# Output projection of a local attention layer: twelve rounded products of high and low parts instead of four plain F32 products

## Chip, cores and metric

The kernel runs on one core of a Trainium2 chip. The metric is the device time of one execution in microseconds.

## What is computed

An adaptive layer norm wraps two blocks: a causal attention with rotary positions, and then two layers of local attention with a gated feed-forward. The input is two sequences of 2048 tokens with 256 channels. The change is in the second block, in the step `x + o @ wo` of each of its two layers:

```python
def _layer(x, wqkv, qs, ksc, wo, lg, lb, w1, b1, w2, b2):
    h = shift_token(x)
    q, k, v = to_heads(split(h @ wqkv, 3))          # 8 heads of 64
    q = l2norm(q) * qs; k = l2norm(k) * ksc
    q, k = rotary_xpos(q, k)
    o = local_attention(q, k, v)                    # windows of 128 tokens: own and previous window, causal
    x = x + o.reshape(b, n, 512) @ wo               # 512 x 256
    ... layer norm, up projection, gate, down projection, residual
```

## The kernel before

The 4096 tokens are 32 tiles of 128 tokens. `setup_phase`, `qkv_phase` and `attention_phase` do the first block; then, for each of two layers, `local_attention_phase` runs over the 32 tiles and `feed_forward_phase` over eight groups of four tiles. Each phase is a block in which every engine has an instruction order of its own, written out by hand, and semaphores link them.

In `local_attention_phase` the engines share the work of a tile like this. TensorE turns the input, makes keys, queries and values (`make_product`, three products of high and low parts for each half of the 256 channels), turns keys and queries, makes the scores of four heads at a time on top of a mask product (`scores`, half 0 and half 1, both in the same two banks `s_ps`), turns the probabilities, weighs the values (`weigh`, into the one bank `o_ps`) and makes the output projection (`project`). VectorE rotates (`make_rotated`), takes row maxima and their bias (`maxima`), normalises (`normalise`) and adds the residual (`residual`). ScalarE takes the exponentials and copies banks into SBUF (`copy_output` for `o_ps`). GpSimd adds the two rotated parts and inverts the norms. SP loads the tiles, ACT's queue the up weights, GpSimd's queue the masks.

The order is skewed over tiles. During tile t, TensorE does the first scores of t, weighs heads of t - 1, projects t - 2, does the second scores of t, weighs the rest of t - 1, and makes values for t + 1, queries and keys for t + 2 and the turned input for t + 3. VectorE's tile starts with the first maxima of t and ends with the rotations of queries and keys of t + 2.

The semaphores that matter here: `scores` waits on `p_done` until ScalarE has read the scores before; `copy_output(t)` waits for the last weighing of t and raises `o_done`; `weigh(t, 0)` waits until `o_done` tells that the bank's last content was copied; `project(t)` waits for `o_done` of t and raises `y_ready`, for which the residual waits.

The projection of a tile is four plain F32 products, one for each 128 of the 512 rows of `wo`:

```python
for x in range(KIN):
    last = pe.matmul(in_ps[:, 1, 0:C], o_t[:, x, :], wo[:, x, :], start=x == 0, stop=x == KIN - 1)
```

The high and low parts of all large weights, `wo`'s too, are already made during the first attention and stored in `weight_parts` in DRAM; the local attention takes `wo` from the input instead. In the trace the names carry the prefix `local_` and lose their numbers: `o_t2` is `local_o_t`, `o_ps2` is `local_o_ps`. F32R, the rounded format, shows as f32 on TensorE and as fp32r where VectorE or ScalarE writes it.

Of the kernel before, what the change touches and what calls it, by code (L numbers as in the profile page):

```python
# [8 lines left out]
F32 = mybir.dt.float32  # L9
# [6 lines left out]
P = 128  # L16
# [51 lines left out]
class Shared:  # L68


    def __init__(self, nc, ctx):
# [11 lines left out]
        self.rstd2, self.centre2, self.offset2 = sb("rstd2", [P, 2, GT]), sb("centre2", [P, 2, GT]), sb("offset2", [P, 2, GT])  # L83
        self.mask_n, self.mask_t = sb("mask_n", [P, P], BF16), sb("mask_t", [P, P], BF16)

# [1232 lines left out]
class LayerWeights:  # L1318
# [3 lines left out]
    def __init__(self, nc, ctx):  # L1322
        sb, _, _ = allocators(nc, ctx, ctx)
        self.w = sb("w_local", [P, 2, CC, 3 * INNER], F32R)
        self.wo = sb("wo_local", [P, KIN, C])

        self.table, self.scale = sb("table", [P, 4, NT, LD]), sb("qk_scale", [P, 4, LD])
        self.w1 = sb("w1", [P, 2, CC, UP], F32R)
        self.b1, self.b2 = sb("b1", [P, 2, HC]), sb("b2", [P, 1, C])
        self.lg, self.lb = sb("lg", [P, CC]), sb("lb", [P, CC])  # L1330
# [17 lines left out]
    def load_output(self, eng, S, io, layer):  # L1348
        first, q = layer * PER_LAYER, S.local
        eng.dma_start(self.wo[:, :, :].rearrange("p k n -> p (k n)"), io["pieces"][ds(first + WO_PIECE, 1), :, 0:KIN * C].rearrange("o p n -> p (o n)")).then_inc(q["wo"], 16)  # L1350

# [111 lines left out]
def local_attention_phase(nc, S, W, io, layer, stage):  # L1463

    with ExitStack() as ctx:
        sb, ps, sem = allocators(nc, ctx, S.sems, f"local{layer}_")
        w, wo, table, scale = W.w, W.wo, W.table, W.scale
        mask_even = sb("mask_even", [P, NT // 2, 2 * P], BF16)
        mask_odd = sb("mask_odd", [P, 1, 2 * P], BF16)
        h = S.h_local  # L1470
# [11 lines left out]
        pt = sb("pt", [P, 2, 4, P])  # L1482
        o_t = sb("o_t2", [P, PAIRS, P])

# [27 lines left out]
        with nc.Block() as block:  # L1512

            @block.sync
            def _(sp):
# [3 lines left out]
                def pair(i):  # L1519
# [4 lines left out]
                    if layer == 0:  # L1524
                        sp.wait_ge(S.x1_out, 16 * i)
                        send_x1(i)

                if layer == 0:
                    send_x1(0)
# [15 lines left out]
            def _(pe):  # L1545
# [51 lines left out]
                def scores(t, p, half):  # L1597

                    pe.wait_ge(q["p_done"], 4 * at(t) + 2 * half + P0 + START)
                    mask = mask_odd[:, :, :] if p else mask_even[:, ds(t // 2 % (NT // 2), 1), :]  # L1600
                    for a in range(2):
# [24 lines left out]
                def weigh(t, x):  # L1626
                    if x == 0:
                        pe.wait_ge(q["v_done"], at(t) + 1 + START)
                        pe.wait_ge(q["o_done"], at(t) + START)
                    pe.wait_ge(q["pt_done"], 4 * at(t) + x + 1 + START)  # L1630
                    for s in range(2):
                        for a in range(2):
                            last = pe.matmul(o_ps[a * LD:(a + 1) * LD, x * P:(x + 1) * P], v[:, s, (2 * x + a) * LD:(2 * x + a + 1) * LD],
                                             pt[:, x % 2, 2 * a + s, :], start=s == 0, stop=s == 1)
                    last.then_inc(q["pv_done"], 1)

                def project(t, more):

                    if more:
                        pe.wait_ge(q["sq_done"], at(t) + 4 + START)  # L1640
                    pe.wait_ge(q["y_read"], at(t) + START)
                    pe.wait_ge(q["o_done"], at(t) + 1 + START)
                    for x in range(KIN):
                        last = pe.matmul(in_ps[:, 1, 0:C], o_t[:, x, :], wo[:, x, :], start=x == 0, stop=x == KIN - 1)
                    last.then_inc(q["y_ready"], 1)
# [40 lines left out]
                make_values(0, 0)  # L1686
                pe.wait_ge(q["wo"], 16 * (layer + 1) + START)
                pe.wait_ge(S.masks_in, 32 * (layer + 1))
# [17 lines left out]
            def _(act):  # L1706
# [39 lines left out]
                def copy_output(t):  # L1746
                    act.wait_ge(q["pv_done"], 4 * at(t) + 4 + P0 + START)
                    act.wait_ge(q["y_ready"], at(t) + START)
                    act.activation(o_t[:, :, :].rearrange("p x n -> p (x n)"), o_ps[:, :], ACT.Copy).then_inc(q["o_done"], 1)

# [49 lines left out]
            def _(dve):  # L1800
# [46 lines left out]
                def normalise(t, x):  # L1847
# [5 lines left out]
                    last.then_inc(q["pn_done"], 1)  # L1853

                def residual(t):
                    dve.wait_ge(q["y_ready"], at(t) + 1 + START)
# [3 lines left out]
                def tile(t, p, more, first=True):  # L1860
                    begins, second = first and t == 0, first and t == 1
                    maxima(t, p, 0)
                    if more:
# [12 lines left out]
                    if not more:  # L1876
                        ahead.norm(dve, G0, 0)
                    maxima(t, p, 1)
                    if more:
                        make_keys(t + 1, 1 - p)  # L1880
# [29 lines left out]
                tiles(dve, tile)  # L1910
                residual(LAST - 1)
                ahead.low(dve, G0)
                residual(LAST)
# [297 lines left out]
def host_arrays(x):  # L2211
# [50 lines left out]
    own, before, none = later, np.ascontiguousarray(np.where(np.arange(P)[None, :] < np.arange(P)[:, None], NEG, 0.0)), np.full((P, P), NEG)  # L2262
    even = np.stack([np.concatenate([own, before if m else none], 1) for m in range(NT // 2)])
    a["mask_even"], a["mask_odd"] = even.astype(np.float32), np.concatenate([before, own], 1)[None].astype(np.float32)
# [14 lines left out]
```

## Time and profile before

| | |
|---|---|
| three runs | 2611.13, 2598.22, 2603.07 us |
| median | 2603.07 us |
| profiled execution | 2600.93 us |
| its span | 2599.3 us |
| PE, matmuls | 2412.2 us busy (93%), 13944 |
| PEld, weight loads | 1519.1 us (58%), 13944 |
| DVE | 2042.5 us (79%), 4213 |
| ACT | 1583.3 us (61%), 3493 |
| POOL | 878.4 us (34%), 922 |
| mean granted clock | 0.967 of 2.4 GHz |

Busy times are shares of the span. PE is TensorE's matmuls, PEld its weight loads, which run beside them; DVE is VectorE, ACT ScalarE, POOL GpSimd, SP the engine that only issues transfers. The ends of matmuls are modelled, so a matmul's last part overlaps the next one's first. The idle time that a row shows before an instruction comes with what released it.

### The profile page before, as it was taken

Reading aid. Unit: us, or ns where it says so; the run is one execution under the profiler, and the core shown is the slowest. Engines: PE = TensorE matmul, PEld = TensorE weight load, DVE = VectorE, ACT = ScalarE, POOL = GpSimd, SP = SyncE. Lnnn points to the kernel's source line nnn. Section 1 sums busy time; section 2 is a strip of 40 time slices with the busy share of each in tenths; the row PEclk is TensorE's granted clock in tenths of the full one; section 3 lists DMA queues with packets and bytes.
Section 4 is the critical chain, followed back from the end, with each engine's and each line's share of the span. In section 5 each row is a group of like instructions: output and inputs, shape, how many; then the busy total and the mean of one; then the engine's idle time right before and its main releaser. Section 6 shows DMA issues by size and latency. Waiting matters only on the chain. (4 is left out here: it accounts for less than half of the span.)

```text
span 2599.3 us, 45967 instructions
## 1 busy us (share of the span) xinstructions
PE 2412.2 (93%) x13944; PEld 1519.1 (58%) x13944; DVE 2042.5 (79%) x4213; ACT 1583.3 (61%) x3493; POOL 878.4 (34%) x922
## 2 busy tenths in 40 slices
PE   6676999999999999997999999999979999999998
PEld 3333444444444444354777777778757777777786
DVE  5888999999999999877777777556567777776665
ACT  3442777777777777744767676534346666665442
POOL 2222445544445544455343434100033333431000
PEclk8786999999999999998999999999989999999999
DMA  3344354456454555542000000300020000001211
GB/s 128 122 125 147 103 132 128 133 147 151 117 138 125 140 149 138 172 147 78 18 21 18 17 19 23 127 27 20 0 67 9 9 9 9 9 18 44 70 51 41
DMA packets 124205, 204.42 MB, mean 79 GB/s; under 512 B 22208, under 2 KB 71424, under 8 KB 120736
## 3 DMA queue, kind: packets, MB, share of 16 engines
q1 hardware_dynamic: 113184, 175.76, 23.8%
q0 software_dynamic: 8656, 21.21, 2.9%
q10 hardware_dynamic: 2240, 5.96, 0.6%
q8 instruction: 58, 0.95, 0.2%
q14 instruction: 67, 0.55, 0.1%
HBM read 124.85 MB, written 54.13 MB: 69 GB/s over the span
## 5 line engine op out<-in xcount | busy, mean ns | idle before, releaser
L1153 ACT ACTIVATE probs<-st_ps 128x512 f32<-128x512 f32 (+3 forms) x640 | 340.1, 531 | 235.3 <-PE o_ps L1097 107.1
L1210 DVE SCALAR_TENSOR_TENSOR geo_x<-geo_rows,kp_t 128x512 f32<-128x512 f32 (+3 forms) x576 | 436.3, 799 | 24.3 <-ACT probs L1157 23.1
L1187 DVE TENSOR_REDUCE chunk_max<-a_ps 128x1 f32<-128x512 f32 (+3 forms) x640 | 361.6, 600 | 22.9 <-PE a_ps L1065 16.0
L1157 ACT ACTIVATE probs<-geo_x 128x512 f32<-128x512 f32 (+3 forms) x640 | 359.5, 562 | 0.7 <-POOL geo_x L1002 0.6
L1561 PE MATMUL local_in_ps<-w_local,local_ht 128*128 128x512 f32 x1152 | 317.2, 414 | 4.2 <-DVE local_ht L1803 4.2
L1737 ACT ACTIVATE local_probs<-local_s_ps,local_bias,local_inv 128x256 f32<-128x256 f32 x512 | 284.5, 569 | 34.2 <-DVE local_bias L1845 34.2
L2043 PE MATMUL ff_ag_ps<-ff_ht_parts,w 128*128 128x512 f32 (+1 forms) x1056 | 255.9, 400 | 13.9 <-DVE ff_gate L2115 10.6
L1097 PE MATMUL o_ps<-probs,vx_first 128*33 128x512 f32 (+3 forms) x1280 | 256.8, 535 | 0.0
L1097 PE MATMUL o_ps<-probs,vx_ 128*33 128x512 f32 (+3 forms) x1280 | 256.5, 534 | 0.0
L2043 PEld LDWEIGHTS ff_ag_ps<-ff_ht_parts,w 128*128 128x128 f32 (+1 forms) x1056 | 196.4, 188 | 68.6 <-DVE ff_gate L2115 19.2
L1561 PEld LDWEIGHTS local_in_ps<-w_local,local_ht 128*128 128x128 f32 x1152 | 206.8, 192 | 41.4 <-issue 2.8
L1925 POOL TENSOR_TENSOR local_qk_nat<-local_rot_c,local_rot_s 128x512 f32<-128x512 f32 x64 | 83.3, 1302 | 425.4 <-DVE local_rot_s L1815 425.4
L1931 POOL TENSOR_TENSOR local_inv<-local_norm,half 128x16 f32<-128x16 f32 x64 | 187.1, 2923 | 111.6 <-DVE local_norm L1830 111.6
L1841 DVE TENSOR_REDUCE local_top<-local_s_ps 128x4 f32<-128x1024 f32 x128 | 156.7, 1224 | 45.6 <-PE local_s_ps L1609 42.4
L1852 DVE TENSOR_SCALAR local_probs<-local_probs,local_rden 128x256 f32<-128x256 f32 x512 | 160.2, 355 | 9.4 <-DVE local_rden L1849 0.3
L2056 PE MATMUL ff_y_ps<-ff_w,ff_act_t 128*128 128x256 f32 x1152 | 151.6, 288 | 14.5 <-DVE ff_act_t L2121 13.9
L1849 DVE RECIPROCAL local_rden<-local_den 128x2 f32<-128x2 f32 x256 | 42.5, 166 | 145.0 <-ACT local_probs L1737 142.4
L2056 PEld LDWEIGHTS ff_y_ps<-ff_w,ff_act_t 128*128 128x128 f32 x1152 | 142.5, 193 | 21.2 <-DVE ff_act_t L2121 21.0
L1744 ACT ACTIVATE local_pt<-local_pt_ps 128x512 f32<-128x512 f32 x256 | 146.5, 604 | 11.3 <-PE local_pt_ps L1623 8.3
L2082 ACT ACTIVATE ff_gate<-ff_ag_ps,b 128x512 f32<-128x512 f32 x96 | 66.0, 688 | 138.4 <-PE ff_ag_ps L2043 87.1
L1609 PE MATMUL local_s_ps<-local_k_t,local_q_t 64*128 64x256 f32 x1024 | 148.0, 408 | 1.3 <-ACT local_q_t L1731 1.3
L1065 PE MATMUL a_ps<-k_first,q_first 96*128 96x512 f32 (+2 forms) x320 | 122.5, 436 | 23.4 <-PEq L278 14.8
(203 smaller groups left out, 4509.5 us busy)
## 6 DMA issues: line engine op xcount, KB each, us to landing
geo_rows<-geo SPq DMA_DIRECT2D x64, 512.0 KB, 7.5
piece_lo<-in_pieces POOLq DMA_DIRECT2D x15, 768.0 KB, 5.2
weight_parts<-piece_hi SPq DMA_DIRECT2D x15, 768.0 KB, 3.4
weight_parts<-piece_lo SPq DMA_DIRECT2D x15, 768.0 KB, 6.1
raw<-out_t SPq DMA_DIRECT2D x128, 64.0 KB
shares_in<-shares SPq DMA_DIRECT2D x64, 128.0 KB, 4.7
q_first<-q_parts SPq DMA_DIRECT2D x24, 256.0 KB, 4.0
k_first<-k_parts SPq DMA_DIRECT2D x24, 256.0 KB, 6.2
```

Source lines behind the costliest of these rows:

```text
L1097: ins = pe.matmul(o_ps[kind * HALF:kind * HALF + VW, g % 2, off:GTOK], vx[s][:, j, :], probs[:, i % PSLOTS, kind, off:GTOK], start=j == 0, ...
L1153: act.activation(probs[:, s % PSLOTS, 0, off:GTOK], st_ps[:, (b * NB + s) % STBANKS, off:GTOK], ACT.Exp).then_inc(q["st_used"], 1)
L1157: act.activation(probs[:, s % PSLOTS, 1, off:GTOK], geo_x[:, s % GSLOTS, off:GTOK], ACT.Exp).then_inc(q["probs_ready"], 1)
L1187: dve.reduce_max(chunk_max[:, it, c:c + 1], a_ps[:, n % ABANKS, 0:width], AX.X).then_inc(q["a_used"], 1)
L1210: dve.scalar_tensor_tensor(out[:, off:GTOK], geo[:, 1, at], kp_t[:, j, ds(b, 1)].rearrange("p o -> p o"), geo[:, 0, at], ALU.add, ALU.mult ...
L1561: last = pe.matmul(in_ps[:, j, :], ht[:, p, a, k, :], w[:, b, k, j * INNER:(j + 1) * INNER], start=i == 0, stop=i == len(steps) - 1)
L1737: last = act.activation(probs[:, hd, :], s_ps[:, a, x % 2 * 2 * P:(x % 2 + 1) * 2 * P], ACT.Exp, bias=bias[:, hd:hd + 1], scale=inv[:, p, ...
L1841: dve.tensor_reduce(top[:, hs].rearrange("p (x a) -> p x a", x=2), s_ps[:, :, :].rearrange("p a (x n) -> p x a n", x=2), AX.X, ALU.max).th ...
L1852: last = dve.tensor_scalar(probs[:, hd, :], probs[:, hd, :], rden[:, hd:hd + 1], None, ALU.mult)
L1931: pool.tensor_tensor(inv[:, p, :], norm2[:, :], S.half[:, :], ALU.pow).then_inc(q["inv_done"], 1)
L2043: last = pe.matmul(ag_ps[0:rows, x % 2, half, :], w1[:, a, k, c0:c0 + rows], ht_parts[:, b, k, :], start=i == 0, stop=i == len(steps) - 1)
L2056: last = pe.matmul(y_ps[:, t, :], act_t[:, a, x, t * P:(t + 1) * P], w2[:, b, x, :], start=(x, i) == (0, 0), stop=x == HC - 1 and i == len ...
```

## The change

The projection becomes twelve products in the rounded format: for each of the four row blocks, high part of o by high part of `wo`, high by low, low by high. ScalarE's copy of `o_ps` now writes the high part in the rounded format; VectorE subtracts it from `o_ps` to make the low part (`low_output`), and raises `o_done` a second time, so that weighing and projection wait for both. `low_output(t - 2)` stands first in VectorE's tile t, except near the end of a layer: that of the last tile but one follows the second maxima of the last tile, and that of the last tile follows the last residual but one. The high part of `wo` is loaded where `wo` was, from `weight_parts`; the low part is loaded by SP at the start of each layer's attention, ahead of the other transfers there. To make room, the even masks shrink from eight to two and lie where the scales of queries and keys were, and the odd mask is the pair of masks of the first attention.

```diff
+        self.masks = sb("masks", [P, 2 * P], BF16)
+        self.mask_n, self.mask_t = self.masks[:, 0:P], self.masks[:, P:2 * P]
...
-        self.wo = sb("wo_local", [P, KIN, C])
+        self.wo = sb("wo_local", [P, KIN, C], F32R)
...
     def load_output(self, eng, S, io, layer):
-        first, q = layer * PER_LAYER, S.local
-        eng.dma_start(self.wo[:, :, :].rearrange("p k n -> p (k n)"), io["pieces"][ds(first + WO_PIECE, 1), :, 0:KIN * C].rearrange("o p n -> p (o n)")).then_inc(q["wo"], 16)
+        self.load_output_part(eng, S, self.wo, layer, 0)
+
+    def load_output_part(self, eng, S, dst, layer, part):
+        source = S.pieces[part, ds(layer * PER_LAYER + WO_PIECE, 1), :, 0:KIN * C]
+        eng.dma_start(dst[:, :, :].rearrange("p k n -> p (k n)").bitcast(F32), source.rearrange("o p n -> p (o n)")).then_inc(S.local["wo"], 16)
...
-        mask_even = sb("mask_even", [P, NT // 2, 2 * P], BF16)
-        mask_odd = sb("mask_odd", [P, 1, 2 * P], BF16)
+        mask_even = W.scale[:, :, :].rearrange("p k d -> p (k d)").bitcast(BF16).rearrange("p (m n) -> p m n", m=2)
+        mask_odd = S.masks[:, :].unsqueeze(1)
...
-        o_t = sb("o_t2", [P, PAIRS, P])
+        o_parts = sb("o_parts", [P, 2, PAIRS, P], F32R)
+        wo_low = sb("wo_low", [P, KIN, C], F32R)
...
+                W.load_output_part(sp, S, wo_low, layer, 1)
                 if layer == 0:
                     send_x1(0)
...
-                    mask = mask_odd[:, :, :] if p else mask_even[:, ds(t // 2 % (NT // 2), 1), :]
+                    mask = mask_odd[:, :, :] if p else mask_even[:, ds((t // 2 % (NT // 2) + NT // 2 - 1) // (NT // 2), 1), :]
...
                 def weigh(t, x):
...
-                        pe.wait_ge(q["o_done"], at(t) + START)
+                        pe.wait_ge(q["o_done"], 2 * at(t) + START)
...
-                    pe.wait_ge(q["o_done"], at(t) + 1 + START)
-                    for x in range(KIN):
-                        last = pe.matmul(in_ps[:, 1, 0:C], o_t[:, x, :], wo[:, x, :], start=x == 0, stop=x == KIN - 1)
+                    pe.wait_ge(q["o_done"], 2 * at(t) + 2 + START)
+                    terms = [(x, o_part, weight) for x in range(KIN) for o_part, weight in ((0, wo), (0, wo_low), (1, wo))]
+                    for i, (x, o_part, weight) in enumerate(terms):
+                        last = pe.matmul(in_ps[:, 1, 0:C], o_parts[:, o_part, x, :], weight[:, x, :], start=i == 0, stop=i == len(terms) - 1)
...
-                pe.wait_ge(q["wo"], 16 * (layer + 1) + START)
+                pe.wait_ge(q["wo"], 32 * (layer + 1) + START)
...
-                    act.activation(o_t[:, :, :].rearrange("p x n -> p (x n)"), o_ps[:, :], ACT.Copy).then_inc(q["o_done"], 1)
+                    act.activation(o_parts[:, 0, :, :].rearrange("p x n -> p (x n)"), o_ps[:, :], ACT.Copy).then_inc(q["o_done"], 1)
...
+                def low_output(t):
+                    dve.wait_ge(q["o_done"], 2 * at(t) + 1 + START)
+                    dve.tensor_tensor(o_parts[:, 1, :, :].rearrange("p x n -> p (x n)"), o_ps[:, :],
+                                      o_parts[:, 0, :, :].rearrange("p x n -> p (x n)").bitcast(F32), ALU.subtract).then_inc(q["o_done"], 1)
...
                 def tile(t, p, more, first=True):
                     begins, second = first and t == 0, first and t == 1
+                    if not begins and not second:
+                        low_output(t - 2)
                     maxima(t, p, 0)
...
                     maxima(t, p, 1)
+                    if not more:
+                        low_output(t - 1)
...
                 residual(LAST - 1)
+                low_output(LAST)
                 ahead.low(dve, G0)
                 residual(LAST)
...
-    even = np.stack([np.concatenate([own, before if m else none], 1) for m in range(NT // 2)])
+    even = np.stack([np.concatenate([own, before if m else none], 1) for m in range(2)])
```

## Rows read from the trace of the kernel before

**Rows 1.** Head of the page, whole kernel.
```profile
span 2599.3 us, 45967 instructions
```

**Rows 2.** Busy time by stage: length, PE, PEld, DVE, ACT, POOL, clock, DMA.
```profile
1230.00:1640.00 410.00, 406.58 (x2963) 304.83 (x2964) 319.94 (x771) 284.44 (x741) 156.42 (x86) 1.00 0.06 19
```

**Rows 3.** Timeline, VectorE: start, us, engine, line, form, [idle before and releaser].
```profile
1233.70 0.42 DVE L1858 TENSOR_TENSOR x<-local_in_ps,x 128x256 f32 x1
...
1622.45 0.42 DVE L1858 TENSOR_TENSOR x<-local_in_ps,x 128x256 f32<-128x256 f32 x1
```

**Rows 4.** Waits of TensorE's weight loads, 1240 to 1600: us, times, longest.
```profile
PEld local_s_ps L1602 <- ACT local_probs L1737: 13.0, 25, 0.6
```

**Rows 5.** Timeline of one tile of layer 0, all engines.
```profile
1399.57 0.61 ACT L1749 ACTIVATE local_o_t<-local_o_ps 128x512 f32<-128x512 f32 x1
...
1400.54 0.69 DVE L1812 TENSOR_TENSOR local_rot_c<-local_in_ps,table 128x512 f32<-128x512 f32 x1
...
1401.15 0.75 DVE L1815 TENSOR_TENSOR local_rot_s<-local_in_ps,table 128x256 f32<-128x256 f32 x2
...
1401.84 1.09 PE L1633 MATMUL local_o_ps<-local_pt,local_v_ring 128*64 128x128 f32 x16
...
1401.95 1.23 DVE L1841 TENSOR_REDUCE local_top<-local_s_ps 128x4 f32<-128x1024 f32 x1
...
1403.50 0.56 ACT L1737 ACTIVATE local_probs<-local_s_ps,local_bias,local_inv 128x256 f32<-128x256 f32 x1 [0.42 <-DVE local_bias L1845]
...
1403.79 1.89 PE L1644 MATMUL local_in_ps<-wo_local,local_o_t 128*128 128x256 f32 x8
...
1405.59 0.21 ACT L1737 ACTIVATION_READ_ACCUMULATOR local_probs<-local_s_ps,local_bias,local_inv 128x1 f32 x1
...
1405.85 0.11 PEld L1602 LDWEIGHTS local_s_ps<-local_mask_even,ident_bf 128*128 128x128 bf16 x2 [0.57 <-ACT local_probs L1737]
...
1407.57 1.23 DVE L1841 TENSOR_REDUCE local_top<-local_s_ps 128x4 f32<-128x1024 f32 x1 [0.53 <-PE local_s_ps L1609]
...
1415.22 1.13 PE L1609 MATMUL local_s_ps<-local_k_t,local_q_t 64*128 64x256 f32 x8
...
1416.40 1.22 DVE L1841 TENSOR_REDUCE local_top<-local_s_ps 128x4 f32<-128x1024 f32 x1
```

**Rows 6.** Groups by line, whole kernel: count, busy us, mean ns, idle before.
```profile
L1644 PE MATMUL local_in_ps<-wo_local,local_o_t 128*128 128x256 f32 x512 | 121.3, 380 | 1.6 <-ACT local_o_t L1749 1.6
...
L1812 DVE TENSOR_TENSOR local_rot_c<-local_in_ps,table 128x512 f32<-128x512 f32 x128 | 88.2, 689 | 14.0 <-PE local_in_ps L1561 8.7
```

**Rows 7.** Timeline of a feed-forward stage, TensorE.
```profile
1873.01 1.58 PE L2056 MATMUL ff_y_ps<-ff_w,ff_act_t 128*128 128x256 f32 x12
...
1876.23 7.74 PE L2056 MATMUL ff_y_ps<-ff_w,ff_act_t 128*128 128x256 f32 x60 [1.64 <-DVE ff_act_t L2121]
```

**Rows 8.** Timeline of layer 0's third tile, VectorE.
```profile
1228.09 0.75 DVE L1815 TENSOR_TENSOR local_rot_s<-local_in_ps,table 128x256 f32<-128x256 f32 x2
...
1229.01 1.23 DVE L1841 TENSOR_REDUCE local_top<-local_s_ps 128x4 f32<-128x1024 f32 x1 [0.17 <-PE local_s_ps L1609]
```

**Rows 9.** Timeline of the end of layer 0's attention.
```profile
1659.09 0.60 ACT L1749 ACTIVATE local_o_t<-local_o_ps 128x512 f32<-128x512 f32 x1 [0.76 <-PE local_o_ps L1633]
...
1660.23 1.29 DVE L1442 TENSOR_TENSOR ff_ht_parts<-ff_hn_ff,ff_ht_parts 128x512 fp32r<-128x512 f32 x2 [3.03 <-ACT ff_ht_parts L1437]
```

**Rows 10.** Timeline of TensorE at the starts of both stages.
```profile
1184.44 0.42 PE L1549 MATMUL local_in_ps<-ident,mod 128*128 128x128 f32 x2 [2.04 <-ACT local_sq L1718]
...
1897.31 0.41 PE L1549 MATMUL local_in_ps<-ident,mod 128*128 128x128 f32 x2 [1.46 <-DMA mod<-x]
...
1927.73 0.61 PE L1602 MATMUL local_s_ps<-local_mask_odd,ident_bf 128*128 128x512 bf16 x2 [1.80 <-ACT local_probs L1737]
```

**Rows 11.** DMA issues by tile: KB each, median us to landing.
```profile
x_again_second<-in_x SPq DMA_DIRECT2D x4, 512.0 KB, 4.2
```

**Rows 12.** Instructions of line 1602, TensorE's sequencer: ns min/median/max.
```profile
L1602 PEldq FUSED_REGOPS  x26: 135/137/154, 1225.3 to 2280.3; - x26
```

More of the change, by code:

```diff
@@ L83, in __init__ @@
         self.rstd2, self.centre2, self.offset2 = sb("rstd2", [P, 2, GT]), sb("centre2", [P, 2, GT]), sb("offset2", [P, 2, GT])
-        self.mask_n, self.mask_t = sb("mask_n", [P, P], BF16), sb("mask_t", [P, P], BF16)
+        self.masks = sb("masks", [P, 2 * P], BF16)
+        self.mask_n, self.mask_t = self.masks[:, 0:P], self.masks[:, P:2 * P]
         self.x3 = sb("x3", [P, B * XS, C])
```

## Prediction, made before the changed kernel had run

> **What bounds the kernel now.** I read the page's first table, then the busy time by stage, then the waits of the stage that the diff touches, and last the timeline of one tile. The profiled execution took 2600.93 us, 1.6 us more than its span of 2599.3 us [rows 1]. Only the two local attention stages are touched; the second runs like the first, and I read the first. Its steady stretch is 410 us long [rows 2], and a tile takes 14.40 us: the residuals of tiles 0 and 27 stand 388.75 us apart [rows 3], over 27 tiles.
>
> TensorE's matmuls are 99% busy there, and the granted clock is 1.00, which is the 2.4 GHz level [rows 2]. That looks as if TensorE set the pace, but one wait returns in every tile: the weight load for the mask of the second half of the scores sits idle until ScalarE has finished the exponentials of the first half, 25 times in the 25 tiles of that window, up to 0.6 us [rows 4].
>
> The timeline shows why [rows 5]. A tile falls into two parts.
> - From the mask at 1405.85 to the end of the next scores (1415.22 + 1.13 = 1416.35) TensorE's records follow on each other without a gap. That part, 10.5 us, is TensorE's.
> - From there the scores' bank has to be emptied: row maxima on VectorE (1401.95, 1.23 us), the small bias, four exponentials on ScalarE (1403.50 to 1405.59 + 0.21 = 1405.80), and the mask at 1405.85. That part, 3.9 us, is a chain of VectorE and ScalarE. TensorE fills it with the weighing at 1401.84, transposes and the output projection at 1403.79, and is done early: eight matmuls of 0.216 us after 1403.79 it could go on at 1405.52, and waits 0.33 us. (0.216 us is the 1.89 us of the eight less the 0.38 us of one [rows 6], over seven gaps.)
>
> So the projection lies beside the chain, and VectorE lies on it. The reader is to see one more thing: the rotated keys end on VectorE at 1401.15 + 0.75 = 1401.90, and the maxima start at 1401.95. There is no hole in front of the maxima.
>
> **The change part by part.** *Projection.* Eight matmul records per tile (512 over 64 tiles) of 128x256 go; twelve in the rounded format come. The feed-forward's second product has this form: twelve of them stand in 1.58 us from the first start to the last end, and sixty in 7.74 us, 0.129 us each [rows 7]. Against the 1.89 us of the eight, twelve take 0.31 us less, so TensorE is free 1.73 - 0.31 = 1.42 us after the first one starts; by the sixty it is 12 x 0.129 = 1.55 us. That is 0.2 to 0.3 us less per tile, beside the chain. This is worth nothing as long as the mask waits for ScalarE.
>
> The Trainium skill (FP8 and Floating Point Precision, TensorE Precision Notes) says that true FP32 goes through the array in four passes, by which sixteen passes would become twelve and a quarter of 1.73 us, 0.43 us, would be saved; the trace has two records per product, each some twice as far apart as a rounded one. In the sum both come to nothing.
>
> *Low part.* One VectorE subtraction of 128x512 with one operand in PSUM and one in SBUF per tile. VectorE's row of that form is the key rotation, 689 ns [rows 6]; one followed by another starts the next after 0.61 us (1400.54 to 1401.15), so some 0.08 us of it overlaps [rows 5]. For tiles 2 to 31 of each layer it stands at the head of the tile, in front of the first maxima. It waits for the copy by ScalarE, which ends at 1399.57 + 0.61 = 1400.18: early enough, no wait. It starts at 1401.82, the maxima at 1402.43 in place of 1401.95: 0.48 us later. Behind them the bias, the exponentials and the mask are later by the same, for each follows the end of the one before it: the first exponential 0.32 us after the maxima end, the mask 0.05 us after the last exponential.
>
> Nothing gives it back: from the mask on TensorE has the same 10.5 us to do. 60 tiles x 0.48 = 28.8 us. Bounds: in the tiles at a stage's start the maxima wait 0.17 us for the scores behind a rotation that ends at 1228.84 [rows 8]; there the delay is 1229.37 - 1229.01 = 0.36 us (21.6 us in all). Without any overlap it is 0.69 us (41.4 us). I take 0.48, as the tiles of the middle stand.
>
> *New wait of TensorE.* The weighing now has to wait until VectorE, too, has read the output bank. It starts at 1402.51 + 0.05 = 1402.56 in place of 1401.84, and behind it in TensorE's order wait the transposes, the projection (first matmul 1404.51) and the mask. The projection is through at 1405.93 to 1406.06; the mask's exponentials are ready at 1405.85 + 0.48 = 1406.33. So this wait costs nothing, by a margin of 0.3 us; the shorter projection is what pays for part of it. With the cover gone it would cost what exceeds 0.3 us, times 60.
>
> *Ends.* After the last tile the chain is copy, low part, projection, residual. The copy ends at 1659.69 [rows 9], VectorE is idle there (3.03 us before the next), so the low part adds 0.74 us and the projection gives back 0.31: 0.43 us per layer, 0.9 us in all. The low part of the tile before the last stands in the last tile behind the second maxima, in front of a projection that is 0.3 us shorter; I take the two as even.
>
> *Starts.* A 512 KB load of the low weights stands on SP's queue ahead of the first store of x1 and of the loads of tiles 2 and 3, and TensorE waits for it before it turns tile 2's input. That turn was released by ScalarE in layer 0 (1184.44) and by tile 2's load in layer 1 (1897.31, after 1.46 us) [rows 10]. A load of 512 KB lands after 4.2 us [rows 11]; the mask load beside it shrinks from 512 to 128 KB, so the bytes moved at the start grow by 128 KB only. Bounds: 0 and 4.2 us per layer. I take 1 us, nearer to nothing, as in layer 0 the turn waits for something else, and in layer 1 the load was already late: 2 us in all.
>
> *The rest.* ScalarE's copy keeps its shape, 0.61 us [rows 5], and is done 1.6 us before the low part wants it. The index of the even mask takes a few more register operations on TensorE's sequencer: today 26 of 135 ns [rows 12], worked off while TensorE still has the products before them queued. I take nothing; without that cover as much again in the 32 even tiles would be 4.3 us.
>
> Sum: 28.8 + 0.9 + 2.0 = 31.7 us on 2600.93, 2632.6 us. The median of the runs shown is 2.1 us above the profiled execution: 2634 us.
>
> **Rivals.**
> - *Faster: TensorE is the bound.* Its 99% speak for it. 64 projections x 0.31 us = 20 us less, about 2583 us. It decides if the low part delays the mask by less than what TensorE is ahead; against it stand 25 waits in 25 tiles: TensorE is already 0.33 us ahead. Chance 0.04. The Trainium skill (Perfetto Trace Analysis, Identifying the Most-Contended Engine) says that matmul busy time is a poor measure, and to take the share of weight loads; that is 304.83 of 410 us here, 74% [rows 2], and the trace agrees.
> - *No change: the low part falls into a hole of VectorE.* VectorE is 78% busy in the stretch (319.94 of 410 us [rows 2]) and waits 0.53 us before the second maxima [rows 5]. If a part of the 10.5 us were VectorE's and not TensorE's, or the low part ran ahead of the key rotation, it would cost 0 to 0.1 us per tile: 2603 to 2612 us. Against it: it stands behind the rotation, and that ends as the scores end. Chance 0.06.
> - *Dearer.* No overlap (0.69 us x 60 = 41.4), or twelve products that take over 0.3 us more than estimated, so that TensorE's new wait ends last (0.2 us more per tile, 12 us), and starts of 4.2 us each: 2645 to 2655 us. The rows for twelve products in a stage of their own speak against it; that their weights come from a tile just written does not appear in any row. Chance 0.12.
> - *Forecast:* 0.78, with a range of its own of 2622 to 2645 us.
>
> **How the numbers follow.** The range reaches from the 0.36 us bound without late starts (21.6 + 0.9 + 2603.07 = 2626) a little down towards the holes, 2618, and up to the dearer case with late starts (41.4 + 0.9 + 8.4 = 50.7, 2654), 2652. What lies outside is the faster case, the no-change case and the top of the dearer one, some 0.15. A change of under 0.5% (13 us) can't be told from none: faster 0.04, same 0.06, slower 0.90.
>
> **What would show it.** Right: in the middle a tile takes 14.9 us; the low part takes 0.69 us between the key rotation and the maxima; the idle time of the mask's weight load, still released by ScalarE, grows or stays at 0.3 us and more; the weighing's weight load waits some 0.7 us for VectorE; VectorE's waits before the second maxima stay at 0.5 us; the projection's twelve matmuls stand in 1.6 us. Wrong: the mask follows the projection without a wait (then TensorE is the bound), the tile stays at 14.4 us (the low part is covered), or the granted clock leaves 1.00; a wait of TensorE of 1.80 us did not lower it in layer 1, the matmuls behind it took 0.61 us as elsewhere [rows 10].

## The result, and the profile after

The changed kernel takes 2628.57 us (median of 4 runs, 2627.54 to 2637.41), the kernel before 2602.87 us (4 runs). The ratio is 1.0101, its 95% interval 1.0084 to 1.0117: 26 us slower. Forecast were 2634 us and a range of 2618 to 2652. The profiled execution took 2627.54 us with a span of 2625.9 us, 26.6 us more than [rows 1].

Line numbers have moved: L1864 is the new subtraction of VectorE, L1651 the projection, L1608 the mask, L1639 the weighing, L1848 the row maxima, L1744 the exponentials, L1756 ScalarE's copy, L1870 the residual.

The pace comes first. Timeline of VectorE, the residuals of tiles 0 and 27 of layer 0 (start, us, engine, line, form), as [rows 3]:

```profile
1233.22 0.42 DVE L1870 TENSOR_TENSOR x<-local_in_ps,x 128x256 f32 x1
...
1634.11 0.42 DVE L1870 TENSOR_TENSOR x<-local_in_ps,x 128x256 f32<-128x256 f32 x1
```

They stand 400.89 us apart, 14.85 us per tile in place of 14.40: 0.45 us more in each tile. Layer 1 gives the same. One tile, all engines, as [rows 5]; in brackets the idle time and what ended it:

```profile
1405.61 0.74 DVE L1822 TENSOR_TENSOR local_rot_s<-local_in_ps,table 128x256 f32<-128x256 f32 x2
1406.27 0.68 DVE L1864 TENSOR_TENSOR local_o_parts<-local_o_ps,local_o_parts 128x512 fp32r<-128x512 f32 x1
...
1406.87 1.21 DVE L1848 TENSOR_REDUCE local_top<-local_s_ps 128x4 f32<-128x1024 f32 x1
...
1407.08 1.09 PE L1639 MATMUL local_o_ps<-local_pt,local_v_ring 128*64 128x128 f32 x16 [0.71 <-DVE local_o_parts L1864]
...
1408.40 0.56 ACT L1744 ACTIVATE local_probs<-local_s_ps,local_bias,local_inv 128x256 f32<-128x256 f32 x1 [0.86 <-DVE local_bias L1852]
...
1408.95 0.36 PE L1651 MATMUL local_in_ps<-wo_local,local_o_parts 128*128 128x256 f32 x1
...
1410.34 0.28 PE L1651 MATMUL local_in_ps<-wo_local,local_o_parts 128*128 128x256 f32 x1
...
1410.75 0.11 PEld L1608 LDWEIGHTS local_s_ps<-qk_scale,ident_bf 128*128 128x128 bf16 x2 [0.34 <-ACT local_probs L1744]
...
1412.47 1.23 DVE L1848 TENSOR_REDUCE local_top<-local_s_ps 128x4 f32<-128x1024 f32 x1 [0.53 <-PE local_s_ps L1615]
```

The subtraction starts when the rotation of the keys lets it, and the maxima 0.60 us after it. The exponentials wait longer for the bias (0.86 us; 0.42 in [rows 5]). The last of the twelve products starts at 1410.34, the next could follow 0.12 us later, at 1410.46; the mask waits for ScalarE until 1410.75. So TensorE is 0.29 us ahead of the mask's release. The waits of the stretch (1240 to 1600 us: us in total, times, longest), as [rows 4], say the same for all tiles:

```profile
PE local_o_ps L1639 <- DVE local_o_parts L1864: 16.2, 24, 0.7
...
PEld local_s_ps L1608 <- ACT local_probs L1744: 7.9, 24, 0.3
```

TensorE's new wait of 0.7 us is there in every tile, and ScalarE still releases the mask in every tile, after 0.33 us in place of 0.52. Groups by line, whole kernel (count, busy us, mean ns, idle before), as [rows 6]:

```profile
L1651 PE MATMUL local_in_ps<-wo_local,local_o_parts 128*128 128x256 f32 x512 | 107.1, 293 | 3.4 <-DVE local_o_parts L1864 3.4
...
L1651 PE MATMUL local_in_ps<-local_wo_low,local_o_parts 128*128 128x256 f32 x256 | 72.1, 282 | 0.0
...
L1864 DVE TENSOR_TENSOR local_o_parts<-local_o_ps,local_o_parts 128x512 fp32r<-128x512 f32 x64 | 43.5, 680 | 5.1 <-ACT local_o_parts L1756 5.0
```

The starts of the stages, TensorE's turn of tile 2, as [rows 10]:

```profile
1183.61 0.41 PE L1555 MATMUL local_in_ps<-ident,mod 128*128 128x128 f32 x2 [2.05 <-ACT local_sq L1725]
...
1909.74 0.41 PE L1555 MATMUL local_in_ps<-ident,mod 128*128 128x128 f32 x2 [1.30 <-ACT local_sq L1725]
```

Both are released by ScalarE; in layer 1 that was a transfer before. Last, the end of layer 0, the last projection and the busy time by stage (length, PE, PEld, DVE, ACT, POOL, clock, DMA):

```profile
1673.16 0.36 PE L1651 MATMUL local_in_ps<-wo_local,local_o_parts 128*128 128x256 f32 x1 [1.51 <-DVE local_o_parts L1864]
...
1675.24 0.41 PE L1651 MATMUL local_in_ps<-wo_local,local_o_parts 128*128 128x256 f32 x1
```

```profile
1671.00:1684.00 13.00, 10.36 (x48) 8.33 (x44) 3.59 (x6) 3.60 (x5) 0.00 (x0) 0.74 0.50 189
```

Here the twelfth product starts 2.08 us after the first, in a tile of the middle 1.39 us. The granted clock of these 13 us is 0.74, so part of them ran at the 1.2 GHz level. At the end of layer 1, after the same wait of 1.51 us, they stand as in the middle.

### The profile page after: what moved, and what is told of

It reads as the page before. It is cut to its first block and busy times, and to the rows that moved or that the text cites. A ratio compares the mean times of both kernels' runs of the same rounds, so it can differ in the third digit from the quotient of the medians.

```text
span 2625.9 us, 46701 instructions
## 1 busy us (share of the span) xinstructions
PE 2398.8 (91%) x14200; PEld 1523.1 (58%) x14200; DVE 2076.1 (79%) x4277; ACT 1583.2 (60%) x3493; POOL 878.2 (33%) x922
## 5 line engine op out<-in xcount | busy, mean ns | idle before, releaser
L1744 ACT ACTIVATE local_probs<-local_s_ps,local_bias,local_inv 128x256 f32<-128x256 f32 x512 | 284.5, 569 | 60.5 <-DVE local_bias L1852 60.5
L1848 DVE TENSOR_REDUCE local_top<-local_s_ps 128x4 f32<-128x1024 f32 x128 | 155.9, 1218 | 41.9 <-PE local_s_ps L1615 41.7
L1639 PE MATMUL local_o_ps<-local_pt,local_v_ring 128*64 128x128 f32 x2048 | 140.6, 279 | 41.9 <-DVE local_o_parts L1864 35.0
L1639 PEld LDWEIGHTS local_o_ps<-local_pt,local_v_ring 128*64 128x64 f32 x2048 | 109.9, 137 | 88.1 <-issue 59.5
```

The lines of the kernel that those rows point to most:

```text
L1744: last = act.activation(probs[:, hd, :], s_ps[:, a, x % 2 * 2 * P:(x % 2 + 1) * 2 * P], ACT.Exp, bias=bias[:, hd:hd + 1], scale=inv[:, p, ...
```

## Experiments

Theory: a tile is a chain of VectorE and ScalarE from the scores to the mask, and a part of TensorE's from there; the subtraction lies on the chain, everything else of the change beside it. Rivals: TensorE is the bound; its new wait pays; the new products or loads pay; any place for the low part costs. Times are medians; each kernel was timed beside runs of the kernel before on the same chip, and the ratios are to those.

**The subtraction away.** The products and loads stay, and TensorE's waits for the low part go with it; the third product of each row block takes the high part again, so what the low part of o adds is left out.

```diff
-                        low_output(t - 2)
...
-                        low_output(t - 1)
...
-                low_output(LAST)
...
-  pe.wait_ge(q["o_done"], 2 * at(t) + START)
+  pe.wait_ge(q["o_done"], at(t) + START)
...
-  pe.wait_ge(q["o_done"], 2 * at(t) + 2 + START)
+  pe.wait_ge(q["o_done"], at(t) + 1 + START)
...
-  ((0, wo), (0, wo_low), (1, wo))
+  ((0, wo), (0, wo_low), (0, wo))
```

> The changed kernel without VectorE's subtraction and without TensorE's wait for it; the twelve rounded products and the loads of the low weights stay (the third product of each four takes the high part of o again, so what the low part of o would add is left out). Theory (VectorE's 128x512 operation in front of the maxima pays, 0.45 us in each of 60 tiles): back to the time before, 2600 to 2605 us, a tile of 14.4 us, and the shorter projection buys nothing. Rival 'TensorE is the bound': the 0.2 to 0.3 us that twelve products save show as soon as the subtraction is gone, 2583 to 2590 us. Rival 'the products or the loads pay': it stays at 2628 us.

Measured: 2605.89 us, ratio 1.0001 (0.9988 to 1.0013). Its residuals of tiles 0 and 27:

```profile
1238.24 0.42 DVE L1870 TENSOR_TENSOR x<-local_in_ps,x 128x256 f32 x1
...
1627.59 0.42 DVE L1870 TENSOR_TENSOR x<-local_in_ps,x 128x256 f32<-128x256 f32 x1
```

That is 14.42 us per tile, as before, and the wait of the mask has only grown:

```profile
PEld local_s_ps L1608 <- ACT local_probs L1744: 16.0, 25, 0.7
```

0.64 us per tile in place of 0.52, in a tile of the same length: the time that the projection saves turns into waiting. "TensorE is the bound" and "the products or the loads pay" are out.

**The subtraction alone, in the kernel before.** It subtracts constants and writes what nobody reads.

```diff
+                def extra(t):
+                    dve.tensor_tensor(spare[...], table[:, 0, 0:8, :]..., table[:, 1, 0:8, :]..., ALU.subtract)
...
+                    if not begins and not second:
+                        extra(t)
                     maxima(t, p, 0)
```

> The kernel before, with its four plain F32 products, and one 128x512 subtraction of constants on VectorE at the head of tiles 2 to 31 of both layers, whose output nobody reads and for which nobody waits (the smaller mask table and its index are taken over too). Theory: 60 x 0.45 = 27 us more than before, 2630 us (2626 to 2634), a tile of 14.85 us. Rival 'TensorE's new wait or the new products pay': 2603 us. Rival 'VectorE has a hole there': 2603 to 2608 us.

Measured: 2633.48 us, ratio 1.0119 (1.0102 to 1.0136). The operation (a group of the stretch from 1240 to 1600 us) and the residuals of tiles 0 and 27, 14.87 us per tile:

```profile
L1857 DVE TENSOR_TENSOR local_spare<-table 128x512 f32<-128x512 f32 x24 | 16.4, 683 | 0.0
```

```profile
1233.36 0.43 DVE L1863 TENSOR_TENSOR x<-local_in_ps,x 128x256 f32 x1
...
1634.94 0.42 DVE L1863 TENSOR_TENSOR x<-local_in_ps,x 128x256 f32<-128x256 f32 x1
```

One operation of 0.68 us without a reader gives the whole loss.

**TensorE's wait away.** The subtraction reads a table in place of the output bank, so no low part of o is made, and the weighing waits for the copy alone.

```diff
-  pe.wait_ge(q["o_done"], 2 * at(t) + START)
...
+  pe.wait_ge(q["o_done"], 2 * at(t) - 1 + START)
...
-  dve.tensor_tensor(o_parts[:, 1, ...], o_ps[:, :],
+  dve.tensor_tensor(o_parts[:, 1, ...], table[:, 0, 0:8, :]...,
```

> The changed kernel, but VectorE's subtraction reads a constant table in place of the output bank, so that TensorE's weighing waits for ScalarE's copy alone, as before (the low part of o is then wrong by that much). Theory: the wait was free, by a margin of about 0.3 us, so nothing changes: 2626 to 2631 us, the weight load of the mask waits some 0.6 us longer than in the changed kernel, and the wait of 0.7 us in front of the weighing is gone. Rival 'the wait of TensorE pays': 2603 to 2615 us.

Measured: 2633.22 us, ratio 1.0125 (1.0103 to 1.0147), 14.88 us per tile; nothing is won. The 0.7 us move to the next wait, 1.09 us per tile in place of 0.33:

```profile
PEld local_s_ps L1608 <- ACT local_probs L1745: 26.2, 24, 1.1
```

**More products.** How far is TensorE ahead? The twelve products are made twice.

```diff
-  for o_part, weight in ((0, wo), (0, wo_low), (1, wo))]
+  for o_part, weight in 2 * ((0, wo), (0, wo_low), (1, wo))]
```

> The changed kernel with the twelve products made twice (the projection then counts twice). Theory: after the projection TensorE is 0.29 us ahead of the mask's exponentials; twelve products more, 0.118 us apart, take 1.42 us, so 1.13 us of them show in each of 60 tiles and 1.42 us at the two last tiles of each layer: some 70 us more than the changed kernel, 2690 to 2708 us, and the mask's weight load waits for ScalarE no longer. Rival 'TensorE is already the bound': 64 x 1.42 = 91 us, 2720 us. Rival 'TensorE has far more room there': 2628 to 2640 us.

Measured: 2707.42 us, ratio 1.0401 (1.0377 to 1.0425), 15.99 us per tile: 1.14 us more than in the changed kernel. Expected were 1.13, the 1.42 us of twelve products less the 0.29 that TensorE was ahead. The mask follows on the 24th product with no wait:

```profile
1410.38 0.36 PE L1651 MATMUL local_in_ps<-wo_local,local_o_parts 128*128 128x256 f32 x1
...
1413.18 0.28 PE L1651 MATMUL local_in_ps<-wo_local,local_o_parts 128*128 128x256 f32 x1
```

```profile
1413.30 0.12 PEld L1608 LDWEIGHTS local_s_ps<-masks,ident_bf 128*128 128x128 bf16 x2
```

**Half a subtraction.** Two of the four column blocks; the other two use the high part again.

```diff
-  for o_part, weight in ((0, wo), (0, wo_low), (1, wo))]
+  for o_part, weight in ((0, wo), (0, wo_low), (1 if x < 2 else 0, wo))]
...
-  dve.tensor_tensor(o_parts[:, 1, :, :]..., o_ps[:, :], ...
+  dve.tensor_tensor(o_parts[:, 1, 0:2, :]..., o_ps[:, 0:2 * P], ...
```

> The changed kernel, but VectorE subtracts for half of the columns only (two of four column blocks; in the other two the high part stands in for the low one). Theory: the price is the time from VectorE's start to its next start, less a little: 128x256 takes 0.42 us, the next starts some 0.34 us after it, so the maxima come 0.20 us later than before, in place of 0.45: 60 x 0.20 = 12 us and the ends, 2614 to 2620 us, a tile of 14.6 us. Rival 'a fixed price for any operation there' (the wait, the semaphore): 2626 to 2630 us.

Measured: 2614.69 us, ratio 1.0038 (1.0021 to 1.0055), 14.60 us per tile: 0.20 us more than before, as expected. The price goes with the operation's length and is not a fixed one. The operation and the maxima behind it:

```profile
1406.73 0.41 DVE L1864 TENSOR_TENSOR local_o_parts<-local_o_ps,local_o_parts 128x256 fp32r<-128x256 f32 x1
1407.06 1.22 DVE L1848 TENSOR_REDUCE local_top<-local_s_ps 128x4 f32<-128x1024 f32 x1
```

The maxima start 0.33 us after the half subtraction and 0.60 us after the whole one; the prices are 0.20 and 0.45 us. The difference, 0.13 to 0.15 us, is about the same in both. It is room that was there: in the kernel before, the maxima start 0.05 us behind the end of the rotation [rows 5], and the subtraction starts 0.08 us ahead of that end.

**Behind the maxima.**

```diff
-                    if not begins and not second:
-                        low_output(t - 2)
                     maxima(t, p, 0)
+                    if not begins and not second:
+                        low_output(t - 2)
```

> The changed kernel with VectorE's subtraction moved behind the first maxima and the bias. Theory (chain and TensorE's own wait): the chain is 0.45 us shorter, but the weighing waits 1.5 us longer for VectorE, and behind it stand the transposes, the projection and the mask: the mask comes some 1.2 us later than in the changed kernel, no longer released by ScalarE but by TensorE's own queue: 60 x 1.2 = 72 us more, 2690 to 2710 us. Rival 'VectorE's sum of work sets the pace, its order does not matter': 2628 us. Rival 'behind the maxima it is off the chain': 2603 to 2610 us.

Measured: 2767.98 us, ratio 1.0631 (1.0608 to 1.0654): in the direction of the theory, and some 60 us beyond it. Residuals stand 16.1 to 16.3 and 17.5 to 17.9 us apart, mostly in turn. TensorE's rows in two tiles that follow each other, with its wait for the subtraction:

```profile
1402.44 1.09 PE L1639 MATMUL local_o_ps<-local_pt,local_v_ring 128*64 128x128 f32 x16 [2.35 <-DVE local_o_parts L1864]
1403.46 1.09 PE L1629 MATMUL local_pt_ps<-ident,local_probs 128*128 128x128 f32 x8
...
1418.52 1.78 PE L1639 MATMUL local_o_ps<-local_pt,local_v_ring 128*64 128x128 f32 x16 [2.17 <-DVE local_o_parts L1864]
1420.23 1.97 PE L1629 MATMUL local_pt_ps<-ident,local_probs 128*128 128x128 f32 x8
```

The same transposes take 1.09 us in one tile and 1.97 us in the next. The busy time by stage has the clock (the column ahead of the last two):

```profile
1360.00:1420.00 60.00, 50.95 (x375) 39.40 (x374) 43.38 (x104) 37.75 (x100) 18.89 (x12) 0.96 0.06 17
1420.00:1480.00 60.00, 53.12 (x388) 41.87 (x385) 39.05 (x93) 33.90 (x87) 19.22 (x10) 0.92 0.04 11
```

**The same, with TensorE kept busy.** If it is the idle time that lowers the clock, useless work must help.

```diff
                     scores(t, p, 0)
+                    if not begins and not second:
+                        for i in range(16):
+                            pe.transpose(pt_ps[:, 1, ...], S.ident[:, :], S.ident[:, :])
                     if not begins:
                         weigh(t - 1, 0)
```

> The kernel with the subtraction moved behind the first maxima came out 57 us slower than the 1.4 us per tile that its chain of waits explains (2768 us; 60 x 1.39 us more than the changed kernel would be 2712 us): after the wait of 2.2 to 2.4 us that TensorE now has in every tile, its products stand twice as far apart for some 4 us in every second tile, and the granted clock of the stage is 0.92 to 0.97. Here the same kernel gets 16 useless transposes of the identity (0.12 us apart, some 2 us) in front of that wait, in a bank that is free then; the computation is the same. Theory (the idle time lowers the clock): more work makes it faster, 2705 to 2722 us, the granted clock of the stage is 1.00, and from the first mask to the second there are 7.4 us in every tile. Rival 'something else in every second tile is slow (the index of the even mask, a buffer)': 2768 us or more. Rival 'the chain behind the low part is longer': 2768 us with a clock of 1.00.

Measured: 2709.36 us, ratio 1.0412 (1.0386 to 1.0439): some 59 us faster (57 by the ratios) with sixteen transposes more in each tile. From the first mask of a tile to its second it takes 7.2 to 7.4 us, residuals stand 16.08 and 16.27 us apart in turn:

```profile
1404.92 0.61 PE L1608 MATMUL local_s_ps<-masks,ident_bf 128*128 128x512 bf16 x2
...
1406.52 1.97 PE L1659 MATMUL local_pt_ps<-ident 128*128 128x128 f32 x16
1408.76 1.09 PE L1639 MATMUL local_o_ps<-local_pt,local_v_ring 128*64 128x128 f32 x16 [0.27 <-DVE local_o_parts L1867]
...
1412.02 0.28 PE L1651 MATMUL local_in_ps<-wo_local,local_o_parts 128*128 128x256 f32 x1
1412.13 0.61 PE L1608 MATMUL local_s_ps<-masks,ident_bf 128*128 128x512 bf16 x2
```

The second mask follows the last product with no wait, and the clock is whole:

```profile
1360.00:1420.00 60.00, 58.67 (x466) 46.84 (x467) 42.70 (x105) 38.15 (x102) 19.30 (x10) 1.00 0.05 16
```

So the order behind the maxima costs 2709 - 2629, some 80 us, by TensorE's late start, and 59 more by the clock. The Trainium skill (TensorE: Matmul & The Clock Gate, HAM oscillation — how this bites in real kernels) describes a kernel that waits in each step and starts each step with a slow array. The trace agrees in part: the wait stands in every tile, but mostly every second tile is slow, with 0.92 and 0.96 granted in the rows above.

**Kept busy at the ends.** Ten such transposes in front of the last projection of each layer of the changed kernel.

```diff
                 weigh(LAST, 3)
+                for i in range(10):
+                    pe.transpose(pt_ps[:, 1, ...], S.ident[:, :], S.ident[:, :])
                 project(LAST, 0)
```

> The changed kernel with ten useless transposes (some 1.2 us) in front of the last projection of each layer, where TensorE waits 1.5 us for VectorE's last low part. Theory (the idle time lowered the clock at the end of layer 0, not at the end of layer 1): the last residual of layer 0 comes 5.5 us after the one before it in place of 6.3, its products stand 0.12 us apart, and the first products of the feed-forward run at the full clock: some 1 to 2 us less in all, too little for the time. Rival 'the clock falls there for another reason (the transfers that begin then)': 6.3 us as before.

A single execution took 2634.5 us, which can't be told from the changed kernel. The last projection of layer 0:

```profile
1677.14 0.36 PE L1651 MATMUL local_in_ps<-wo_local,local_o_parts 128*128 128x256 f32 x1 [0.27 <-DVE local_o_parts L1866]
...
1678.51 0.28 PE L1651 MATMUL local_in_ps<-wo_local,local_o_parts 128*128 128x256 f32 x1
```

It takes 1.37 us in place of 2.08, and the last residual stands 5.46 us behind the one before it, as in layer 1 (5.47), in place of 6.31. One end that keeps its clock proves little, as the ends of the other kernels show. Left unfilled, a wait of 1.51 or 1.52 us stands in front of the last projection at ten ends (both layers of the changed kernel, of "TensorE's wait away", of "More products" and of the two kernels with the subtraction behind the maxima). The products behind it were slow at three of the ten: layer 0 of the changed kernel and of "TensorE's wait away", layer 1 of "More products". After 0.79 to 1.25 us (eight ends) they never were; after 1.58 and 2.68 us (the four ends of the two GpSimd kernels below) they always were. So the falls go with longer waits and not with one layer; why it was these three ends of the ten, no run shows.

**The low part on GpSimd.** ScalarE copies the bank a second time, unrounded, into a buffer that is free then; GpSimd subtracts.

```diff
-                        low_output(t - 2)
...
+  act.activation(qk[:, 0, ...], o_ps[:, :], ACT.Copy).then_inc(q["o_done"], 1)
...
+  pool.wait_ge(q["o_done"], 3 * at(t) + 2 + START)
+  pool.tensor_tensor(low, plain, high.bitcast(F32), ALU.subtract).then_inc(q["o_done"], 1)
```

> The changed kernel with the same result, but the low part made by GpSimd: ScalarE copies the output bank twice, rounded and plain, at the place of its one copy, where it has 1.9 us with nothing to do; GpSimd subtracts the one from the other ahead of its two sums; VectorE makes nothing new, and TensorE's weighing waits for ScalarE alone. Theory: VectorE's chain is as before, GpSimd's 1.3 us end some 2 us before the projection wants them: 2600 to 2606 us, a tile of 14.4 us; no gain on the kernel before, because the shorter projection lies beside the chain. Rival 'any path for the low part costs' (GpSimd's operation holds up VectorE beside it, or its sums come late): 2615 to 2630 us. Rival 'TensorE is the bound': 2583 to 2590 us.

Measured: 2619.1 us, ratio 1.0062 (1.0043 to 1.0081): the theory's 2600 to 2606 us missed it, and the rival's range holds it. A tile takes 14.52 us, 0.12 more than before, and the row of an operation that the edit does not touch is longer:

```profile
1304.52 1.27 POOL L1939 TENSOR_TENSOR local_qk_nat<-local_rot_c,local_rot_s 128x512 f32<-128x512 f32 x1 [0.22 <-POOL local_o_parts L1951]
1305.51 0.30 DVE L1854 SCALAR_TENSOR_TENSOR local_bias<-local_top,local_inv 128x4 f32<-128x4 f32 x1
1305.74 1.29 POOL L1934 TENSOR_TENSOR local_qk_nat<-local_rot_c,local_rot_s 128x512 f32<-128x512 f32 x1
...
1311.17 0.16 DVE L1854 SCALAR_TENSOR_TENSOR local_bias<-local_top,local_inv 128x4 f32<-128x4 f32 x1
```

The bias of the first half runs beside a GpSimd sum and takes 0.30 us; that of the second half runs alone and takes 0.16 us. In the stretch from 1240 to 1600 us it is 0.22 to 0.32 us in all 25 tiles for the first half and 0.16 us in every tile for the second. The long ones all end 0.02 us after the GpSimd sum that ran when they began (here 1304.52 + 1.27 = 1305.79, and 1305.51 + 0.30 = 1305.81), so the bias looks held until that sum ends and not merely slowed. VectorE's maxima, which read one bank and nothing from SBUF, take 1.22 us beside such a sum and without it. The bias lies on the chain. The last two tiles cost some 3 to 4 us per layer, where GpSimd's 1.27 us and the second copy lie open, and the last products run at the lower clock in part. So the rival is right in its first reason: GpSimd's operation holds up VectorE's beside it.

**GpSimd out of the bias's way.** Query sum, low part, wait for the bias, key sum; the last two low parts are VectorE's again.

```diff
...
-                    output_parts(t - 1)
                     add_queries(t + 2)
+                    output_parts(t - 1)
+                    pool.wait_ge(q["top_done"], 2 * at(t + 1) + 1 + START)
                     add_keys(t + 2)
```

> The version with the low part on GpSimd, mended by what its trace showed: VectorE's small bias operation, which lies on the chain, took 0.23 to 0.30 us in place of 0.16 us where a GpSimd sum ran beside it, and the last two tiles of a layer paid 0.5 and 2.4 to 3.2 us for GpSimd's slower way. Here GpSimd makes the query sum, then the low part, then waits for the bias, then makes the key sum; the last two low parts of each layer are VectorE's, as in the changed kernel. Theory (GpSimd beside VectorE slows the small operation): a bias of 0.16 us again, a tile of 14.42 us, the ends of the changed kernel, 2605 to 2610 us. Rival 'the new copy or TensorE's products cost the 0.1 us per tile': it stays at 2612 to 2616 us. Rival 'the key sum now comes late': over 2620 us.

Measured: 2608.55 us, ratio 1.0009 (0.9998 to 1.0020); it computes what the changed kernel does. A tile takes 14.41 us, and the bias is short again. The query sum, in front of which GpSimd had nothing to do for 7 us, the low part, the bias and the key sum:

```profile
1303.62 1.27 POOL L1943 TENSOR_TENSOR local_qk_nat<-local_rot_c,local_rot_s 128x512 f32<-128x512 f32 x1 [6.97 <-DVE local_rot_s L1825]
...
1304.85 1.27 POOL L1955 TENSOR_TENSOR local_o_parts<-local_qk_nat,local_o_parts 128x512 fp32r<-128x512 f32 x1
1306.33 0.16 DVE L1855 SCALAR_TENSOR_TENSOR local_bias<-local_top,local_inv 128x4 f32<-128x4 f32 x1
...
1306.58 1.28 POOL L1938 TENSOR_TENSOR local_qk_nat<-local_rot_c,local_rot_s 128x512 f32<-128x512 f32 x1 [0.46 <-DVE local_bias L1855]
```

What is left above the kernel before, if anything, lies at the ends: the last residual of a layer comes 6.76 and 6.62 us after the one before it, in place of 5.05. So the loss belongs to the place of the subtraction, not to twelve products. No version here beats the kernel before: what the products save is worth nothing while the mask waits for ScalarE.

## Why the prediction was right, and where not

*The low part* carried the sum and held: 0.48 us per tile were predicted, 0.45 came (0.43 and 0.48 in turn), 27 us of 28.8. The experiments without it, with it alone and with half of it show that it is the cause. The tile of 14.85 us, the 0.7 us of the weighing and the 0.53 us before the second maxima came as predicted.

*TensorE's new wait* was free, with a margin of 0.29 us where 0.3 was worked out; taking the wait away won nothing, and of twelve products more all but that margin showed. The mask's wait did not grow, which the prediction held possible; it shrank from 0.52 to 0.33 us, still above 0.3.

*The projection* lies beside the chain, as said. Its size: from the first product to the mask that follows at once 2.92 us for 24 (1410.38 to 1413.30 in the kernel with more products), less 1.42, are 1.50 us for twelve, against 1.73 for the eight records: 0.23 us, inside the 0.2 to 0.3. From the first start to the last end it is 1.67 us.

*Ends.* 0.43 us per layer was right in layer 1 (the last residual 5.47 us after the one before it, 5.05 before). In layer 0 it was 1.26 us. The step that failed is the clock: the term for the ends took it as whole, and the last sentence of the prediction argued so from a single wait of 1.80 us without a fall. Here 1.51 us went with a fall in layer 0 and without one in layer 1, so that one wait proved nothing. What decides between the two stays open.

*Starts* were mis-sized: 2.0 us for the load of the low weights, and none came. The load landed 3.9 and 3.4 us after its issue, at 1176.4 and 1902.6, some 7 us ahead of the turn of tile 2. In both layers that turn stands as far behind the stage's first turn as before, within 0.1 us, and ScalarE releases it. The register operations cost at most 0.02 us per tile: the kernel without the subtraction has them too, and its tile takes 14.42 us.

*The sum.* The terms that came make 27 + 1.7 = 28.7 us; the span grew by 26.6. The 2 us of difference lie in stages that the change does not touch (0.8 us ahead of layer 0's attention, 1.5 us in the feed-forward behind it). In the other kernels the first residual stood at 1233 to 1238 us, so such stages differ by more than that between executions, and nothing is read into it. So the forecast lay 5 us too high: 2.0 by the starts and 1.8 by the low part, less 0.8 by the end of layer 0, and these 2 us, which no step of it covers. (The prediction's 2632.6 + 2.1 make 2634.7, not 2634.)

## What to carry to other kernels

An engine that is 99% busy need not be the bound if one wait returns in every tile. Here an operation on the chain that ends that wait cost its time to the next start, less the room that was already there; work beside the chain cost nothing until the wait was used up. Before a step is cheapened on one engine at the price of an operation on another, ask which of the two the wait ends on. GpSimd, with nothing to do for 7 us per tile, was the place for the new operation, as long as its work didn't run beside the short operation of the chain.

## What the runs showed of the hardware

- A GpSimd sum of 128x512 beside it made VectorE's 128x4 operation 0.22 to 0.32 us long in place of 0.16: by the trace it ended 0.02 us after the sum. The Trainium skill (GPSIMD Engine Reference, Specifications) names contention for the shared memory interface with VectorE instructions that have two inputs in SBUF. The bias is one, and the trace agrees; 0.1 us in each of 60 tiles on the chain is 6 us.
- Waits of TensorE of 2.2 to 2.4 us in each tile brought its clock to the lower level in mostly every second tile (1.97 us in place of 1.09 for the same transposes); filling them with useless transposes made the kernel some 59 us faster.
- A 128x512 subtraction on VectorE is 0.68 us long in the trace, but the next instruction starts 0.60 us after it, and on this chain it cost 0.45 us, for some 0.14 us of room was there already.
- Twelve rounded 128x256 products hold TensorE for 1.50 us; four plain F32 ones (eight records, 0.216 us apart) for 1.73.
